# Opening, both routing ends and the tile table of a two-layer attention and expert kernel, reordered

**Profiler page.** The page is one execution under the profiler, slowest core; times in us unless marked ns, Lnnn a source line. Parts: engine busy times, 40 slices in busy tenths (PEclk is TensorE's granted clock), DMA queues, the critical chain, the costliest instruction groups (busy, mean ns, idle before and its releaser), DMA issues.

```text
span 693.0 us, 15998 instructions
## 1 busy us (share of the span) xinstructions
PE 614.6 (89%) x5288; PEld 482.2 (70%) x5307; DVE 450.0 (65%) x1188; ACT 363.8 (52%) x1000; POOL 351.4 (51%) x524
## 2 busy tenths in 40 slices
PE   7889998888785998987999999999999879699894
PEld 3556665554474997856787878787878667589884
DVE  6678888887651763246676767676767684556545
ACT  3157667665532643355657575757575643144441
POOL 6131555554355475333445656565655664536551
PEclk9999999999998999999999999999999999899999
DMA  9941333500234533230000101000000013255445
GB/s 285 381 171 68 130 150 147 218 17 16 76 99 122 170 117 118 73 128 24 1 24 5 37 5 36 5 14 5 12 5 13 6 53 117 69 166 145 133 139 182
DMA packets 36885, 63.81 MB, mean 92 GB/s; under 512 B 5646, under 2 KB 24340, under 8 KB 34486
## 3 DMA queue, kind: packets, MB, share of 16 engines
q1 hardware_dynamic: 31510, 52.66, 23.4%
q0 software_dynamic: 4544, 8.44, 3.6%
q10 hardware_dynamic: 752, 1.70, 0.8%
HBM read 35.08 MB, written 28.62 MB: 92 GB/s over the span
## 4 chain that ended last, share of the span: by engine, by line
PE 69%; DVE 11%; ACT 7%; issue 5%; another core or an unknown queue 3%; DMA 3%; POOL 1%; SPq 0%; DVEq 0%; POOLq 0%; ACTq 0%
PE ps L867 9%; PE ps L827 7%; PE ps L969 5%; PE ps L995 4%; PE ps L824 4%; ACT sg L1403 4%; PE ps L916 4%; PE ps L553 4%; PE ps L613 3%; PE ps L981 3%; PE ps L521 3%; PE ps L581 3%; PE ps L956 3%; PE ps L930 3%
## 5 line engine op out<-in xcount | busy, mean ns | idle before, releaser
L2335 POOL DMA_INDIRECT results<-ye,dsti x78 | 78.3, 1004 | 72.2 <-issue 26.6
L1591 DVE TENSOR_REDUCE work<-ps 128x4 f32<-128x1024 f32 x64 | 78.4, 1225 | 23.1 <-PE ps L587 15.0
L2263 POOL DMA_INDIRECT dispatch<-pay,sloti x64 | 65.5, 1023 | 40.9 <-DVE sloti L1670 25.1
L1403 ACT ACTIVATE sg<-ps,nb 128x128 f32<-128x128 f32 (+1 forms) x128 | 52.4, 435 | 61.6 <-DVE nb L1993 61.6
L2008 DVE COPY work<-ps 128x768 f32<-128x768 f32 x64 | 61.3, 957 | 35.6 <-PE ps L969 31.1
L1243 ACT ACTIVATE work<-ps 128x1024 f32<-128x1024 f32 x64 | 65.5, 1024 | 34.5 <-PE ps L581 24.7
L867 PE MATMUL ps<-w_dn,ht 128*128 x546 | 72.3, 282 | 12.1 <-DVE ye L1908 4.1
L867 PEld LDWEIGHTS ps<-w_dn,ht 128*128 128x128 f32 x546 | 67.0, 195 | 16.2 <-issue 15.0
L1986 DVE TENSOR_REDUCE mx<-ps 128x6 f32<-128x768 f32 x64 | 60.9, 951 | 22.9 <-PE ps L956 22.6
L1403 ACT ACTIVATE work<-ps,nb 128x128 f32<-128x128 f32 (+1 forms) x128 | 52.3, 434 | 37.0 <-DVE nb L1993 37.0
L827 PE MATMUL ps<-ex,w_up 128*128 128x128 f32 (+3 forms) x300 | 57.7, 340 | 14.6 <-ACT ex L1320 12.9
(11 more groups left out here) (198 smaller groups left out, 1469.5 us busy)
## 6 DMA issues: line engine op xcount, KB each, us to landing
dispatch<-w_up SPq DMA_DIRECT2D x16, 1096.5 KB, 7.0
w_up<-in_wgu SPq DMA_DIRECT2D x24, 352.0 KB
w_up<-in_w SPq DMA_DIRECT2D x24, 256.0 KB
xt<-dispatch SPq DMA_DIRECT2D x30, 129.0 KB
ct<-in_ctxT SPq DMA_DIRECT2D x16, 128.0 KB, 3.0
w_dn<-in_w SPq DMA_DIRECT2D x1, 2048.0 KB, 9.8
ybuf<-results SPq DMA_DIRECT2D x16, 128.0 KB
stage<-in_w1p SPq DMA_DIRECT2D x3, 512.0 KB, 8.8
```

The lines of the kernel that those rows point to most:

```text
L1403: ac = act.activation(p1[pp % 4][:, e, cols], bk[:, cols], ACT.Exp, scale=SC1, bias=nb1[:, pp % 2, e, t:t + 1], accum_out=rs1[:, pp % 2, e ...
L1591: ve.tensor_reduce(mx0[:, g // 2, :, k:k + 33:32].rearrange("p t e -> p e t"), ps[:, 0:2, :].rearrange("p e (t n) -> p e t n", t=QT), AX, ...
L2263: po.indirect_dma_start(xs[l], bass.IndirectOffsetOnAxis(ap=sloti[:, par(b), t, ch:ch + 1], axis=0), pay[:, par(b), t, ch, :], None, bound ...
L2335: po.indirect_dma_start(yc[l], bass.IndirectOffsetOnAxis(ap=dsti[:, u % 8, n:n + 1], axis=0), ye[:, k, n, :], None, bounds_check=TOPK * T ...
```

**Timings so far.**

| | us |
|---|---|
| median of 3 runs | 695.99 |
| lowest and highest run | 692.49, 697.06 |
| profiled execution | 694.81 |
| its span | 693.0 |
| TensorE busy | 614.6 (89%) |
| DVE, ACT, POOL busy | 450.0, 363.8, 351.4 |
| granted TensorE clock, mean | 0.975 |

**Computes.**

```python
x = x + _L0_xattn_ref(_layernorm(x), ctx_1024, ctx_1024, mask, mask, Wq, bq, Wk, bk, Wv, bv)   # 16 heads of 8, hash mask
x = x + _L0_ffn_ref(_layernorm(x), W_router, b_router, W1, b1, W2, b2)                         # relu, 512 wide
x = x + _L1_xattn_ref(_layernorm(x), ctx_1024, ctx_1024, w_q, w_k, w_v, w_o)                   # 16 heads of 64, causal
x = x + _L1_ffn_ref(_layernorm(x), W_gate, Wg, Wu, Wd)                                         # silu gate, 352 wide
```

```python
logits = xf @ W_gate
w, idx = jax.lax.top_k(logits, 2)
w = softmax(w)
for e in range(8):
    h = silu(xf @ Wg[e]) * (xf @ Wu[e])
    out = out + h @ Wd[e] * cw[:, e:e + 1]     # cw: w at the token's two experts, else 0
```

**Modification.**

**Opening.** DVE does the statistics of x's tiles 0 and 1, splits the weights, normalises batch 0's `xn` itself (POOL did), then takes the statistics of tiles 2 and 3. POOL makes the roots for two tiles at first and for the other two after the context split. The bias split is shared between engines: its casts are made by ACT (`bias_high`), its differences by DVE (`bias_rest`, `bias_parts`). TensorE's dummies are 4 in place of 8 and 6 in place of 18.

**Layer 0's routing end (`last0`).** TensorE, ACT and DVE take the same work in another order, given in the diff and the rows below.

**Layer 1's entry (`prologue1`).** TensorE does the masks of batch 0 (they were in `body1`) and waits for the fourth value copy before the dummies, now 11.

**Layer 1's routing end (`epilogue1`).** The output projection, in two portions, stands ahead of tile 0's up matmuls; the transpose, the logits and the prefix of the last batch stand between parts of tile 0's down matmuls; ACT and DVE follow that order.

**Table.** `later_table` becomes `doubles_table` (tiles 5 to 14, published by itself) and `singles_table` (15 to 23). Packing is one product with powers of 8 (`packed`) and one sum (`words_of`). `first_table` gets a last part that prepares for the later tiles. SyncE issues the load of tile 5's weights before it waits for the transfers of the last batches.

```diff
+                if t == NA:
+                    weights(l, t, words)
+                    for k_ in range(2):
+                        sp.wait_ge(*after(l, f"sent{k_}", 16 * QT * TOPK * B // 2))
                 if t >= 4:
...
                 tile_in(0, 0)
                 logits(0, d, None)
-                tile_up(0, 0, (0,))
                 mix0(b, 3)
-                tile_up(0, 0, (1,))
                 prefix(0, d, after(0, "idx_done", 2 * no(d) + 2))
                 tile_in(0, 1)
                 untranspose0(b)
+                tile_up(0, 0)
                 tile_up(0, 1)
-                pe.wait_ge(s["o_mul"], no(b) + 1)
-                tile_down(0, 0)
-                tile_in(0, 2)
                 pe.wait_ge(*after(0, "hp_done", no(d) + 1))
                 transpose_t2(0, b, None)
+                tile_in(0, 2)
                 logits(0, b, None)
-                tile_up(0, 2, (0,))
+                pe.wait_ge(s["o_mul"], no(b) + 1)
+                tile_down(0, 0, (0,))
                 prefix(0, b, after(0, "idx_done", 2 * no(b) + 2))
-                tile_up(0, 2, (1,))
+                tile_down(0, 0, (1,))
+                tile_up(0, 2)
                 tile_down(0, 1)
                 tile_in(0, 3)
...
             transpose_x(0, (0, 0), None)
-            keep_busy(8, 6)
+            keep_busy(4, 6)
             pe.wait_ge(s["cb_ready"], 16)
             pe.wait_ge(s["wqk_split"], 1)
             pe.wait_ge(s["mask_ready"], 1)
@@ -896,7 +907,7 @@
             pe.wait_ge(s["bias_ready"], 1)
             project0((0, 0), 0)
             project0((0, 0), 1)
-            keep_busy(18, 6)
+            keep_busy(6, 6)
...
                 pe.wait_ge(*qk(c, 4))
-                keep_busy(12, 2)
+                masks1(c, 1, True)
+                pe.wait_ge(*vv(c, 4))
+                masks1(c, 0, True)
+                keep_busy(11, 7)
                 transpose_x(1, c, None)
                 for u in (4, 5):
-                    project1_after(c, u, vv(c, u - 3), u)
-                pe.wait_ge(*vv(c, 4))
...
                 tile_in(1, 0)
-                tile_up(1, 0, (0,))
                 mix1(b, 6, False)
                 turn1(b, 7, False)
-                tile_up(1, 0, (1,))
+                pe.wait_ge(*after(1, "hp_done", no(d) + 1))
+                early, late = (0, 1, 2, 3, 4, 5), (6, 7)
+                output1(b, after(1, "t2_evac", no(d) + 1), 7, (0,), early)
                 mix1(b, 7, False)
-                tile_up(1, 0, (2,))
+                for k in early:
+                    pe.matmul(ps[:, 7, P:S], ot1[:, k, P:S], wo1[:, k, :], start=False, stop=False, skip_group_check=True)
+                pe.wait_ge(*after(1, "pv_evac", 4 * no(b) + 4))
+                for t in range(QT):
+                    for k in late:
+                        mm = pe.matmul(ps[:, 7, t * P:(t + 1) * P], ot1[:, k, t * P:(t + 1) * P], wo1[:, k, :], start=False,
+                                       stop=(k == M1 - 1), skip_group_check=True)
+                mm.then_inc(s["op_psum"], 1)
+                tile_up(1, 0, full)
                 tile_in(1, 1)
-                pe.wait_ge(*after(1, "hp_done", no(d) + 1))
-                output1(b, after(1, "t2_evac", no(d) + 1))
+                transpose_t2(1, b, None)
+                tile_down(1, 0, (0,))
+                logits(1, b, None)
+                tile_down(1, 0, (1,))
+                prefix(1, b, after(1, "idx_done", 2 * no(b) + 2))
                 tile_up(1, 1, full)
-                tile_down(1, 0, (0,))
-                transpose_t2(1, b, None)
-                tile_down(1, 0, (1,))
-                logits(1, b, None)
                 tile_in(1, 2)
-                tile_up(1, 2, (0,))
-                prefix(1, b, after(1, "idx_done", 2 * no(b) + 2))
-                tile_up(1, 2, (1, 2))
+                tile_up(1, 2, full)
                 tile_down(1, 1)
...
+            def bias_high(cols, rest):
+                need(act, s["bias_rest"], rest)
+                act.activation(browh[:, cols], brow[:, cols], ACT.Copy).then_inc(s["bias_high"], 1)
+
+            bias_k, bias_q = slice(0, G * P), slice(G * P, NB)
+            bias_high(bias_k, 0)
+            bias_high(bias_q, 0)
...
+            def packed(w):
+
+                cols = [t[:, 4 * w.start:4 * w.stop].rearrange("p (w j) -> p w j", j=4) for t in (whichp, packm)]
+                eights = cst("eights")[one, None, :].broadcast_to([1, w.stop - w.start, 4])
+                return ve.scalar_tensor_tensor(out=cols[1], in0=cols[0], scalar=float(E - 1), in1=eights, op0=ALU.min, op1=ALU.mult)
+
+            def words_of(l, w):
+
+                parts = packm[:, 4 * w.start:4 * w.stop].rearrange("p (w j) -> p w j", j=4)
+                with nc.allow_low_precision(reason="packed numbers are whole"):
+                    return ve.tensor_reduce(tile_e[:, l, w], parts, AX, ALU.add)
...
+            def bias_rest(cols, high):
+
+                x, h = brow[:, cols], browh[:, cols]
+                ve.wait_ge(s["bias_high"], high)
+                ve.scalar_tensor_tensor(out=x, in0=h, scalar=cst("part1")[split3, :], in1=x, op0=ALU.mult,
+                                        op1=ALU.add).then_inc(s["bias_rest"], 1)
+
+            def bias_parts(cols, high):
 
                 x, h, o = brow[:, cols], browh[:, cols], brow_out[:, cols]
-                link(ve.tensor_copy(h, x))
-                link(ve.scalar_tensor_tensor(out=x, in0=h, scalar=cst("part1")[split3, :], in1=x, op0=ALU.mult, op1=ALU.add))
-                link(ve.tensor_copy(h, x))
+                ve.wait_ge(s["bias_high"], high)
                 ve.scalar_tensor_tensor(out=o, in0=h, scalar=cst("part2")[split3, :], in1=x, op0=ALU.mult,
                                         op1=ALU.add).then_inc(s["bias_ready"], 1)
...
                 choose(0, d)
+                first_table(0, (4,))
                 place(0, d)
                 copy_x0(1)
                 attend0(b, (0, 1))
                 added0(b)
                 stats(0, b, 1)
                 norm_out(0, b)
-                take_y(0, 0)
+                pick(0)
                 choose(0, b)
                 place(0, b)
+                doubles_table(0)
+                take_y(0, 0)
                 weight_gap(0)
-                later_table(0, 0)
+                singles_table(0, 0)
                 take_y(0, 1)
-                later_table(0, 1)
-                later_table(0, 2)
+                singles_table(0, 1)
                 take_y(0, 2)
...
-            for part in range(2):
-                for k in range(4):
-                    stats0(k, part)
-                ve.wait_ge(s["ln0_stats"], 4 * (part + 1))
+            for first in (0, 2):
+                for part in range(2):
+                    for k in (first, first + 1):
+                        stats0(k, part)
+                    ve.wait_ge(s["ln0_stats"], 2 * first + 2 * (part + 1))
+                if first == 0:
+                    ve.wait_ge(s["wqk_hi"], 1)
+                    ve.tensor_tensor(wqk[:, :, 1, :], stage[:, 0, :].rearrange("p (w n) -> p w n", w=2), wqk[:, :, 0, :],
+                                     ALU.subtract).then_inc(s["wqk_split"], 1)
+                    normalise(0, (0, 0), 0, lambda t: xn[:, 0, t, :], "xn_ready", (s["rs0_ready"], 1))
             ve.wait_ge(s["consts_in"], 16)
-            ve.wait_ge(s["bias_in"], 16)
+            bias_k, bias_q = slice(0, G * P), slice(G * P, NB)
+            bias_rest(bias_k, 1)
+            x_low(0, (0, 0))
             ve.wait_ge(s["cb_ready"], 16)
-            split_bias(slice(0, G * P))
-            ve.wait_ge(s["wqk_hi"], 1)
-            ve.tensor_tensor(wqk[:, :, 1, :], stage[:, 0, :].rearrange("p (w n) -> p w n", w=2), wqk[:, :, 0, :],
-                             ALU.subtract).then_inc(s["wqk_split"], 1)
-            x_low(0, (0, 0))
-            split_bias(slice(G * P, NB))
+            bias_parts(bias_k, 3)
+            bias_rest(bias_q, 2)
+            bias_parts(bias_q, 4)
             qk0((0, 0), 0)
...
-                gates(0)
                 attend1(b)
                 stats(1, b, 1)
+                gate(0, 0)
+                gate(0, 1)
+                norm_out(1, b)
+                gate(0, 2)
+                choose(1, b)
+                place(1, b)
+                doubles_table(1)
                 gate(1, 0)
                 gate(1, 1)
-                norm_out(1, b)
+                take_y(1, 0)
                 gate(1, 2)
-                take_y(1, 0)
-                choose(1, b)
-                place(1, b)
                 weight_gap(1)
-                later_table(1, 0)
+                singles_table(1, 0)
                 gates(2)
                 take_y(1, 1)
-                later_table(1, 1)
-                later_table(1, 2)
...
-            roots0(1, 0, 4)
-            norm_in0((0, 0))
+            roots0(1, 0, 2)
             context_split(0, (0, 0))
             po.wait_ge(s["consts_in"], 16)
```

(1 more changed line is left out.)

175 lines of the change are left out of this document (92 added, 83 removed).

**Estimate beforehand.** TensorE, busy 89% of the span, was taken as the bound. Terms -3.1 - 0.4 + 0.65 - 1.4 + 0 = -4.25 gave 690.6 us from the profiled 694.81, 691.7 by the median; forecast 691.4, range 685.5 to 696.3.

**Effect.** Change in run time: -1.3%.

The changed kernel takes 689.75 us in the median of 4 runs (684.01 to 691.14), the kernel before 696.52 (692.49 to 699.04). The ratio is 0.9873, with a 95% interval of 0.9833 to 0.9912: 1.3% faster. The profiled execution took 691.14 us (span 689.3), which is the slowest of the four, and before's profiled execution was one of its faster ones, so the two traces are only 3.7 us apart.

A forecast was written before the change was run, and what follows sets the result against it.

The forecast's parts named there:

- within 1%: Whole kernel: time differs from before by no more than 1%, about what a measurement can resolve; chance 0.65.
- faster by over 1%: Whole kernel: time below 689.0 us; chance 0.31.
- Opening: -3.1: Kernel start: earlier biases and fewer dummies start scores 4.5 or 3.2 us earlier, less 1.5 for a low clock; -3.1 us.
- Layer 0's routing end: -0.4: End of layer 0's routing: tile 3's up matmuls at about 204.5 instead of 204.93; -0.4 us, from -1 to +2.
- one wait of 1.02 is now covered by mix0: Layer 0's routing end: TensorE's 1.02 us wait for tile 0's up weights is hidden by work that stood behind it.
- The eight transfers stay back to back: Layer 0's routing end: POOL's transfers run without a gap, so the 5.55 us stall and 3.78 at half clock stay.
- Entry: +0.65: Layer 1's start: a value copy and two masks delay the dummies and the chain behind; +0.65 us, from 0 to +1.5.
- First table: -1.4: Layer 1's first table: fewer small vector operations ahead of the row maximum; -1.4 us, from -0.9 to -1.9.
- slower: Whole kernel: TensorE's pauses in the new orders drop its clock, 2.4 us per fall; 697.8 us with three; chance 0.07.
- Layer 1's routing end: 0: End of layer 1's routing: transfers begin 4.4 us earlier, but tile 3's up matmuls stay; 0 us, from -0.5 to +1.2.
- Tables and loads: 0: SyncE's earlier load of tile 5's weights: those weights aren't waited for at either routing end; 0 us.
- The broken burst: Layer 1: POOL pauses after batch 7's transfers, half the stall goes, tile 3 at full clock; 685.5 us; chance 0.27.

The follow-up runs named there:

- the opening alone: The kernel before with only the changed opening: ratio 0.997 to before (0.9938 to 1.0001).
- before's second trace: The kernel before, unchanged, run again for another trace: a single time of 699.64 us (span 697.8).
- the second trace: The changed kernel, unchanged, run again for another trace and more times: ratio 0.9898 to before (0.9845 to 0.9952).
- the old order: The changed kernel with before's order of TensorE, ScalarE and VectorE in layer 1's routing end, new tables kept: ratio 0.9883 to before (0.9846 to 0.9919).
- tables alone: The kernel before with the new tables and SyncE's earlier weight load, old opening, entry and orders: ratio 0.9972 (0.9939 to 1.0005).
- spaced kernel: The changed kernel with POOL holding back results of tiles 0, 1 and 2 until tiles 2, 3 and 4 are multiplied back: ratio 0.9868 to before.
- paced kernels: The changed kernel, and separately the kernel before, with POOL's results held to TensorE's pace for tiles 0 to 11: ratios 0.994 and 0.9956 to before.

**Why the prediction was right or wrong.**

The measured 689.75 us lies in the range, and the sign was right. The likeliest time was 1.7 us too high, and the case "within 1%" (0.65) lost to "faster by over 1%" (0.31), by 0.3%. That the time came so near is in part luck: the opening was put 1 us too high and layer 0's routing end 2 us too low, and the two offset each other. Several of the signs that the prediction names came out against it: the scores began at 20.50 and not before 19.5, k's bias was ready at 13.9 and not by 13.5, the wait in layer 1 shrank by 2.05 (3.84 for 2.20 + 3.69), and tile 3's up matmuls in layer 0 came at 207.79, 2.9 later than before, while tile 4's came 1.3 earlier.

**Opening: -3.1, and 2.1 against before's first trace** (1.9 alone; against before's second trace 3.0). Two steps were off. The transpose came at 10.68 and not at 9.5, and k's bias at 13.9 and not at 12.7. The normalise took 1.32 for the 0.61 that I had read in another place, and the root's first step 1.25 for 0.23, with VectorE's weight split (7.05 to 8.28) beside it. The Trainium skill, "SBUF — State Buffer", Terms, says that VectorE and GpSimd share one port pair, and that the loser of it fully blocks; the rows agree: POOL's 0.23-us operation ends at 8.36, when the split has ended. The other step, the clock, was right in kind: the projections ran at half clock, and the six dummies stood right ahead of the scores. Its worth isn't fixed, as the first body's fall comes and goes.

**Layer 0's routing end: -0.4 (down to -1), and some -2.5.** This is the term that was mis-sized. The step that failed is "one wait of 1.02 is now covered by mix0 ... but batch 7's chain keeps its length". The length did nearly stay, but the start moved: mix0 no longer stands behind that wait (1.02) and the first half of tile 0's up matmuls (1.03), so `pay` comes at 193.26, 2.2 us earlier than the opening alone would give, and with it both batches' transfers. "The eight transfers stay back to back" held in the second trace and not in the first, where the wait delayed tile 1's result and the run broke after six. In the first TensorE's pause was 4.38 for 6.21, in the second 2.07 and 2.83, and the first pause moved to tile 3 in both. The wait of up to 0.8 for the table ahead of tile 0's copy was real, and longer: the row at 201.15 has 1.23 behind VectorE's `ye`. The estimate of 2.3 to 3 us for the table was good: the thirteen operations from 197.63 on took 2.4. But the 0.15 that it calls the pace of dependent operations is the duration of one; their pace in before's trace is 0.19 (203.19, 203.38, 203.57).

**Entry: +0.65, and 0.** I took the dummies for the binding piece, as the chain had it. In the same trace the normalised rows were ready at 297.0, only 0.5 us before the transpose, and in the changed kernel they are what it waits for: the load of results (3.12), sums, root, norm. A chain names the last release; it doesn't say how close the next one was.

**First table: -1.4, and -1.7, but hardly in the changed kernel itself.** The size was right: it shows in all six traces with the new table in which the clock doesn't fall at 563 to 567 us. In the other four, both of the changed kernel's among them, it does, and batch 6's transfers gain 0.2 or lose 0.65 against batch 5's. None of the four traces with the old table has a fall there. Whether the new table brings it on isn't shown; a fall that came with the edit is what the rival "slower" had in mind.

**Layer 1's routing end: 0, and some -0.4** (1.4 in the mean against 1.0 with the old order), which the traces can't tell from 0, nor from the -1.3 of the means. Near in the sum, with batch 7's transfers 1.5 to 2.6 earlier against batch 6's (I had 4.4), which the wait behind them took back. In the first trace tile 3 ran at half clock (4.53) and tile 4 at full clock (2.86), the other way round from before; in the second both ran at full clock.

**Tables and loads: 0.** Right (tables alone: nothing at tile 5 and later).

**The rest of the gain.** Taken at equal events, the terms sum to about 1.9 + 2.5 + 0 + 1.7 + 0.4 = 6.5, against 8.8 by the first ratio and 7.1 by the second; without the table's 1.7, of which the changed kernel's traces show little, it is 4.8. One piece of the rest has a place: before's clock falls at 264 us, at the end of layer 0, and the changed kernel's falls nowhere near it in either trace. The four traces without that fall gain 1.0 to 1.1 us on before from tile 12's to tile 14's results. What else is left has no place in the code that I could show. The mean granted clock of the changed kernel's four runs is 0.975, 0.978, 0.975 and 0.982, and the last of them is 7.1 us shorter in span than the first; so a few falls more or less are worth as much as the whole change. The rival "slower" did not come in the time, but one of its falls did, at 563 to 567 us.

**The broken burst** came in layer 1 in both traces and in layer 0 in the first alone, and brought less than its 5 us. Its premise, that half of the wait goes, held in layer 1 (2.80 for 5.29, and 2.79 in the second trace). The fall of the clock stayed in the first trace, for tile 3 in place of tile 4, and was gone in the second (2.86); there batch 6's transfers to tile 4's results gained 2.0 us on before.

**What to carry over.**

Price a reordering by what it lets start earlier, not only by the waits that it covers: moving attention and a prefix ahead of 2 us of independent matmuls moved the whole routing chain by those 2 us. Before a wait is counted as binding, look how late the runner-up is. Where executions of one kernel differ by more than the edit, compare event by event, and use segments without a fall of the clock. And read a second trace of the same kernel before naming a cause: here it had the same work, but another pattern of transfers and waits.

**What the runs showed of the hardware.**

- By runs of indirect transfers on POOL the other engines wait for an unnamed releaser. In before's traces TensorE stood still for 6.2 and 5.3 us behind eight (layer 0 and 1), in the changed kernel's first for 4.4 and 2.8 behind six, in the spaced kernel for 1.4 and 0.5 behind four. Neither the number nor the end of the run fixes the wait: in six traces of nine TensorE stood still and went on again while a run of eight in layer 0 still lasted (2.07 and then 2.83 in the changed kernel's second trace), and a run of four results in before had ScalarE wait for 2.67. The spaced and paced kernels moved these waits with the transfers. Why the other engines' signals don't get through meanwhile isn't known; nothing here tells whether the profiler has a part in it.
- TensorE's clock falls to its lower level at different moments in executions of the same kernel: in layer 0's first body at 30 to 34 us in seven of the fourteen traces, old openings and new, which costs 1.5 us (of two kernels with before's opening on one chip, the one without the fall is 2.1 us earlier than before's first trace at batch 0's transfers, the one with it 0.6). In the first body of layer 1 (309 to 321 us) it falls in all fourteen, for varying lengths; at 589 to 607 us, behind layer 1's routing end, in ten.
- POOL's and VectorE's operations stretched each other where they met in the opening: POOL's took 1.25 for 0.23 beside the weight split, and VectorE's normalise 1.32 for 0.61 beside POOL's context split.
